# Re-ordering the transition from the MLP stage to the attention stage: later weight loads, values without a copy, the second sample's norm inside the MLP stage, the last tile's sums moved

## The diff under test

- Start-up: the wait for `up_lo_ready` stands ahead of the loads of the query, key, value and output weights.
- ScalarE runs a one-column `Exp` after the last `gelu`, ahead of the quantised tile's copy.
- The values of sample 0 are written straight to `v`, so `move_v(0)` is gone; GpSimd sets the constant columns of both `v` and `v_next`.
- The norm of sample 1 (`mean_squares_a(1)`, `rms_of_a(1)`, `normalise_a(1)`) stands inside the MLP of sample 7.
- The scales of the last tile are found at step 1 of `body(0)`, no longer in unit 7 of the MLP; `down` of tile 2 stands at step 1 and no longer at 0, `down` of tile 3 at step 8 (bank `T`) and no longer at 13 (bank `M[0]`), the two `centre` calls at steps 4 and 16, no longer 6 and 17. `norm_scale(LAST)` stands first in GpSimd's queue of `body(0)`.

```diff
@@ sync
         load_x(1)
         load_xt(1)
+        sp.wait_ge(up_lo_ready, 2 * DC)
         for n in (2 * G_QKVO, 2 * G_QKVO + 1):
             load_weights(n)
-        sp.wait_ge(up_lo_ready, 2 * DC)
@@ scalar
         for b in range(NB):
             body(b)
+        act.activation(ms[:, 1:2], ms[:, 0:1], ACT.Exp)
         copy_quant(LAST, 2)
@@ vector
-                if u % 2:
+                if u % 2 and (b, u) != (LAST, 7):
                     find_scales(b, u // 2)
@@ gpsimd
         def norm_scale(b):
             pool.wait_ge(mv_ready, b * 4 + 4)
+            wait(pool, xc_ready, b * 4)
@@ places
-    M_MS_1, M_NEGATE = (7, 3), (7, 6)
-
-    DOWN_2, QUANT_3, QT_3, DOWN_3, CENTRE = 0, 3, 6, 13, (6, 17)
+    M_MS_1, M_NORM_1, M_NEGATE = (6, 7), (7, 4), (7, 6)
+
+    DOWN_2, SCALES_3, QUANT_3, QT_3, DOWN_3, CENTRE = 1, 1, 3, 6, 8, (4, 16)
@@ weigh_values
                 if t == 0:
-                    pe.wait_ge(v_ready, b + 1)
+                    pe.wait_ge(*((v_ready, b) if b else (vn_ready, 2)))
@@ tensor body
                         if step == DOWN_3:
-                            claim(0, k.m_y, NB * 4)
-                            down(LAST, 3, M[0])
+                            claim("T", k.m_y, NB * 4)
+                            down(LAST, 3, T)
@@ copy_v
-                wait(act, v_ready, b)
+                wait(act, v_ready, b - 1)
                 if b == 0:
-                    act.wait_ge(set_ready, 2)
+                    act.wait_ge(set_ready, 4)
                 act.activation(
-                    v_next[:, 2 * i:2 * i + 2, 0:NH * VW]
+                    (v_next if b else v)[:, 2 * i:2 * i + 2, 0:NH * VW]
@@ vector body
-                    if step == 1 and attend:
+                    if step == 1 and attend and b:
                         move_v(b)
                     if b == 0:
                         if step == DOWN_2:
                             add_mlp(LAST, 2)
-                        if step == DOWN_3 + 1:
-                            add_mlp(LAST, 3, M[0])
+                        if step == SCALES_3:
+                            find_scales(LAST, 3)
+                        if step == DOWN_3:
+                            add_mlp(LAST, 3, T)
@@
-                        if step == 0:
+                        if step == 0 and b:
                             normalise_a(b + 1)
@@ vector attention
+                    if at == M_NORM_1:
+                        normalise_a(1)
@@ gpsimd body
                 if b == 0:
+                    norm_scale(LAST)
                     for n in range(6):
                         rest_weights(n, n + 3)
-                        if n == 2:
-                            norm_scale(LAST)
@@ gpsimd attention
                 if at == (5, "end"):
-                    rows = v_next[:, :, 0:NH * VW].rearrange("p t (h c) -> p t h c", c=VW)
-                    pool.memset(rows[:, :, :, DH:VW], 1.0).then_inc(set_ready, 1)
-                    pool.memset(v_next[:, :, NH * VW:VR], 1.0).then_inc(set_ready, 1)
+                    pool.wait_ge(k.m_wl, NB * 2)
+                    for to in (v, v_next):
+                        rows = to[:, :, 0:NH * VW].rearrange("p t (h c) -> p t h c", c=VW)
+                        pool.memset(rows[:, :, :, DH:VW], 1.0).then_inc(set_ready, 1)
+                        pool.memset(to[:, :, NH * VW:VR], 1.0).then_inc(set_ready, 1)
                 if at == (LAST, "bias"):
+                    rms_of_a(1)
                     pool.wait_ge(k.m_l0_up, NB * 2)
                     set_ones((2, 3))
-                if at == (LAST, "end"):
-                    rms_of_a(1)
```

More of the change, by code:

```diff
@@ L858, in vector @@
             body(b)
-        return add_mlp, centre
+        return add_mlp, centre, find_scales
     def gpsimd(pool, attention):
@@ L964, in adapter_and_mlp @@
     k.m_full, k.m_x1, k.m_x3, k.m_y, k.m_qt = full_ready, x1_ready, x3_ready, y_ready, qt_ready
+    k.m_wl = wl_ready
     k.m_prod, k.m_l0_up, k.m_wt_lo, k.m_value = prod_ready, l0_up, wt_lo_ready, value_mm
@@ L1789, in attention @@
                     negate_max(0, 0)
-            add_mlp, centre = mlp_vector(dve, attention)
+            add_mlp, centre, find_scales = mlp_vector(dve, attention)
             body(0, True, True, False, False)
```

## The program it belongs to

```python
# 1. adapter, whose weights depend on the sample (h = cond_256)
Wd_b = Wd + 0.1 * (h @ Wdd.T + bdd).reshape(B, 128, 256)
Wu_b = Wu + 0.1 * (h @ Wdu.T + bdu).reshape(B, 256, 128)
x = x + relu(x @ Wd_b.T + bd) @ Wu_b.T + bu
# 2. gated MLP, 1024 hidden columns, activations and down weights quantised
hn = x * (scale * rsqrt(mean(x * x) + 1e-6))
val, gate = split(hn @ up_w.T)
x = x + act_quant(val * gelu(gate)) @ weight_quant(down_w).T
# 3. conditioned layer norm
x = ((x - mean) * rsqrt(var + 1e-5) * weight + bias + tanh(h @ lin_w.T + lin_b)) * weight + bias
# 4. transformer: 16 heads of 16 columns, then a gated MLP of 1024
xa = gamma * rmsnorm(x) + beta
x = x + alpha * (softmax(0.25 * q @ k.T) @ v @ W_o.T)
x = x + alpha2 * ((silu(xc @ gate_w.T) * (xc @ hidden_w.T)) @ out_w.T + out_b)
```

## Baseline

| | before |
|---|---|
| median of 3 runs | 1166.57 us (1165.21 to 1167.39) |
| profiled execution, its own time | 1165.66 us |
| span of its trace | 1163.8 us |
| busy: TensorE (PE), VectorE (DVE), ScalarE (ACT), GpSimd (POOL) | 1080.0, 716.0, 637.1, 372.4 us |
| granted TensorE clock, mean over the span | 0.96 |
| wait of PE for the sum of tile 1 ahead of `down` of tile 2 (at 366.39 us) | 1.50 us |

### Its profile

One profiled execution on the slowest core, in us unless ns is written; L12 is line 12 of the kernel. 1 busy time (PEld: TensorE's weight loads), 2 busy tenths in 40 slices (PEclk: granted clock), 3 DMA queues, 4 the chain that ended last, 5 costly groups with the idle time before them and its releaser, 6 DMA issues.

```text
span 1163.8 us, 18652 instructions
## 1 busy us (share of the span) xinstructions
PE 1080.0 (93%) x6950; PEld 728.7 (63%) x6950; DVE 716.0 (62%) x1077; ACT 637.1 (55%) x992; POOL 372.4 (32%) x306
## 2 busy tenths in 40 slices
PE   5638999999998978999999999999999999989978
PEld 2117887787865423666566667666666657647768
DVE  1246877676577676666757665665666665664242
ACT  0205777767665665646645655654564664555431
POOL 0014457455430351312412332321331241223233
PEclk9758999999998889999999999999999999999989
DMA  9991111100321431321221121131132122100000
GB/s 331 407 279 37 37 37 37 38 19 35 93 55 37 146 91 29 109 56 28 84 69 50 65 74 44 38 120 37 38 105 60 29 83 71 50 10 2 10 10 19
DMA packets 49049, 86.37 MB, mean 74 GB/s; under 512 B 9024, under 2 KB 21312, under 8 KB 46720
## 3 DMA queue, kind: packets, MB, share of 16 engines
q1 hardware_dynamic: 44480, 80.99, 21.3%
q10 hardware_dynamic: 4480, 4.20, 1.5%
HBM read 61.82 MB, written 23.07 MB: 73 GB/s over the span
## 4 chain that ended last, share of the span: by engine, by line
PE 65%; DVE 3%; issue 3%; ACT 3%; POOL 1%; POOLq 0%; ACTq 0%; DVEq 0%
PE fill_pair L81 13%; PE bank L1260 11%; PE fill_pair L82 10%; PE fill_pair L83 10%; PE score_pair L1248 9%; PE score_pair L1229 5%; PE bank L1268 1%; DVE maxes L1656 1%; ACT probs L1505 1%; PE score_pair L81 1%; PE score_pair L82 1%; PE score_pair L83 1%; PE bank L1299 1%; PE bank L1184 1%; PE fill_pair L1279 1%
## 5 line engine op out<-in xcount | busy, mean ns | idle before, releaser
L1656 DVE TENSOR_REDUCE maxes<-score_pair 128x2 f32<-128x1024 f32 x244 | 299.0, 1225 | 213.2 <-PE score_pair L1229 212.2
L1505 ACT ACTIVATE probs<-score_pair 128x1024 f32<-128x1024 f32 x256 | 261.6, 1022 | 204.4 <-PE score_pair L1248 204.0
L1824 POOL TENSOR_TENSOR hid_lo<-full_c,hid_hi 128x512 fp32r<-128x512 f32 x64 | 83.3, 1301 | 267.0 <-ACT hid_hi L1535 267.0
L81 PE MATMUL fill_pair<-act_t_hi,wt_hi 128*128 128x256 f32 x512 | 156.7, 306 | 1.4 <-DVE act_t_hi L1633 1.4
L82 PE MATMUL fill_pair<-act_t_lo,wt_hi 128*128 128x256 f32 x512 | 145.2, 284 | 0.0
L83 PE MATMUL fill_pair<-act_t_hi,wt_lo 128*128 128x256 f32 x512 | 145.0, 283 | 0.0
L1260 PE MATMUL bank<-probs,v 128*32 128x512 f32 x1024 | 142.2, 628 | 0.3 <-issue 0.2
L1248 PE MATMUL score_pair<-stack_q,stack_k 49*128 49x512 f32 x512 | 130.2, 504 | 10.5 <-ACT probs L1505 9.5
L81 PEld LDWEIGHTS fill_pair<-act_t_hi,wt_hi 128*128 128x128 f32 x512 | 98.1, 192 | 59.8 <-issue 57.2
L1229 PE MATMUL score_pair<-stack_k,stack_q 48*128 48x512 f32 x488 | 102.9, 417 | 5.9 <-DVE maxes L1656 5.6
L81 PE MATMUL score_pair<-up_hi,h_hi 128*128 128x512 f32 x256 | 105.1, 410 | 2.5 <-POOL h_lo L863 2.5
(11 more groups left out here) (180 smaller groups left out, 2010.9 us busy)
## 6 DMA issues: line engine op xcount, KB each, us to landing
qk_scratch<-split SPq DMA_DIRECT2D x32, 512.0 KB, 2.8
stack_q<-qk_scratch SPq DMA_DIRECT2D x192, 64.0 KB, 2.2
stack_k<-qk_scratch SPq DMA_DIRECT2D x192, 64.0 KB, 2.2
stage<-wdd_t SPq DMA_DIRECT2D x8, 1024.0 KB, 9.2
stage<-wdu_t SPq DMA_DIRECT2D x8, 1024.0 KB, 11.7
xt<-x_t SPq DMA_DIRECT2D x8, 512.0 KB, 3.8
xres<-x SPq DMA_DIRECT2D x8, 512.0 KB, 6.1
wt_raw<-pieces SPq DMA_DIRECT2D x8, 512.0 KB, 4.8
```

Source lines behind the costliest of these rows:

```text
L81: pe.matmul(out, left[0], right[0], start=start, stop=False)
L1505: act.activation(probs[:, t % 2, 2 * jj:2 * jj + 2, :], ST[:, :, :], ACT.Exp, scale=DH ** -0.5).then_inc(exp_ready, 1)
L1656: dve.tensor_reduce(out[:, :, 4 * jj + t], pair[:, :, :], axis=AX.X, op=ALU.max).then_inc(max_ready, 1)
L1824: pool.tensor_tensor(out, value, hi, ALU.subtract)\
```

## Measured

Run time went down by 0.56%.

The changed kernel took 1159.44 us (median of 5 runs, 1156.13 to 1160.99) against 1165.21 us for the kernel before (5 runs, 1163.57 to 1167.39). The ratio is 0.9944, 95% interval 0.9928 to 0.9961: faster by 5.8 us, 0.56%. The prediction was 1162.6 us with a range of 1158.3 to 1166.3, so the time lies inside, nearer its fast end. (The prediction counted its 4.0 us from 1166.57 us, the median of the first three runs of the kernel before; the five runs have 1165.21 us.)

A forecast was written before the change was run, and what follows sets the result against it. TensorE bounds the kernel until the MLP-to-attention transition; then TensorE, VectorE and ScalarE wait for each other. Net 1.5 us from VectorE's queue plus 2.5 us for the clock gives 4.0 us: 1162.6 us, range 1158.3 to 1166.3.

The forecast's parts named there:

- Start-up does nothing: Start-up: moving the wait ahead of the weight loads gains nothing, since the wait is met already (66.53 against 73.18 us).
- VectorE's 1.87 us are all on the path: MLP-to-attention transition: VectorE loses the norm's four products (1.12 us) and the values' copy (0.75 us), all before the next maxima.
- The charge of 0.4 us: Last MLP sample: cost of the norm moved there, with VectorE busy 5.42 of 6 us; leaves 1.5 us of 1.87.
- The table load and the scales, priced at nothing: Transition: ScalarE's 1.28 us load runs beside VectorE's queue, not added; the 1.21 us scales' reduce moves later, removing nothing.
- The clock, half of 5 us: Some 20 us after the transition at clock 0.50: shorter waits may keep it up, 5 us at one half, so 2.5.
- the 1.5 us for VectorE's queue: Transition: what is left of VectorE's 1.87 us after charging 0.4 us for the norm in the last MLP sample.

## Review

### Why the prediction was right in its number and only half right in its reasons

**The main cause.** The gain comes from two places in the first attention stage, the one that also finishes the last MLP sample. TensorE is not full there and waits in turn for VectorE and ScalarE. The first place is its head: the exp table is loaded early, the scales of the last tile are found later, and the down product of tile 2 stands one step later. With these three alone on the kernel before, steps 0 to 8 went from 26.0 to 23.1 us and the time from 1166.05 to 1162.88 us (ratio 0.9978, 0.9955 to 1.0001); in the changed kernel these steps took 22.2 us, and the last 1.0 us of that is the norm and the copy that left the head, which the MLP stage pays back. The second place is the layer norm's `centre` of the last sample, one step earlier: its four passes now run while GpSimd stands still, 1.38 us instead of 3.42, and steps 16 to 31 went from 32.8 to 28.2 us. With this one call put back to step 17, these steps took 32.1 us and the changed kernel went from 1159.44 to 1162.14 us. In both places TensorE's clock also stayed at 1.00 for longer (0.76 and 0.87 instead of 0.50 in the two windows of the head, 1.00 instead of 0.91 from 400 to 420 us); that the shorter waits did this is plausible but not shown by itself.

**"Start-up does nothing": right for the wait, open for the time.** The wait that was moved had been met long before, and the weights are issued 0.42 us behind the load ahead of them (0.43 before). But in all five profiled kernels with the moved wait, the stretch from the first MLP product to the first down product took 23.9 to 24.1 us, and 23.0 us in all four without it; 12 or 13 products there took over 0.55 us each, against 7 or 8. The MLP began at 91.8 to 93.1 us with the moved wait and at 92.3 to 93.5 us without, so little of that 1.0 us was won ahead of it. The moved wait alone wasn't tried, and why more of the first products are slow is open.

**"VectorE's 1.87 us are all on the path": wrong.** The prediction took the four products of the norm (1.12 us) and the copy of the values (0.75 us) off the path and charged 0.4 us for the norm in the MLP stage, 1.5 us net. With both put back the kernel took 1159.21 us against 1159.44: together they are worth nothing that can be measured. The head does get longer, but by 1.0 us and not by 1.87, and the MLP stage gets 1.3 us shorter (272.2 to 270.9 us). Of these 1.3 us, 1.1 stand behind the first down product and are the price of the norm: from there to the first `scores_t` of body(0) it took 248.1 us in all four profiled kernels with the norm in the MLP stage and 247.0 to 247.2 us in all five without it. The charge of 0.4 us was too small and laid on the wrong engine: not only VectorE's products moved, but also ScalarE's squares for that norm, and these now stand ahead of a `gelu` of the MLP, which before started right behind the MLP's own squares (326.05 us) and after had to let the four squares pass. ScalarE's timeline after:

```profile
326.22 0.40 ACT L1456 ACTIVATE junk<-xres 128x256 bf16<-128x256 f32 x1
...
328.24 0.67 ACT L533 ACTIVATE gelu<-score_pair,rms 128x512 f32<-128x512 f32 x1
```

Behind that TensorE waits 0.90 us for ScalarE's scaled tile and 2.16 us for the maximum. The next rows are those two, TensorE's timeline after:

```profile
329.70 0.49 PE L1232 MATMUL fill_pair<-stack_k,stack_q 48*128 48x512 f32 x2 [0.90 <-ACT full L525]
334.34 0.50 PE L1232 MATMUL fill_pair<-stack_k,stack_q 48*128 48x512 f32 x2 [2.16 <-DVE maxes L1659]
```

Before, three waits of at most 1.1 us stood in this stage. The length of an operation on a busy engine was counted as a gain, although what ended TensorE's waits at the head was mainly the order of the work.

**The table load and the scales, priced at nothing: wrong.** The prediction set the 1.28 us of the table load aside because they run beside VectorE's queue, and said that the later scales remove nothing. But it is these moves, with tile 2's down product, that make the head shorter: the first two steps stand 2.10 us apart instead of 4.01, and putting them back took the median from 1159.44 to 1165.08 us. (Ten runs in two groups: the six below 1166 us have a median of 1162.7 us, the other four lie above 1171 us.) The rows of the kernel before hint at how the moves share this. The first `exp` ended 3.46 us behind the first `scores_t` and now ends 2.05 us behind it, so the table load did hold up the second `scores_t`; and TensorE stood 1.50 us ahead of tile 2's down product for a sum that came behind the scales' reduce (1.21 us) in VectorE's queue. Which of the three does most wasn't tried.

**The clock, half of 5 us: it was kept up for longer, but its size isn't settled.** From 367 to 374 us it was 0.76 and from 374 to 387 us 0.87, against 0.50 and 0.50. How much of the head's 3.9 us is clock and how much is shorter waits remains open. Filling TensorE's idle time with products of no use, on the kernel before, raised the clock to 0.69 and 0.91 in these windows and gained nothing in steps 0 to 8 (26.1 us), where the fillers cost time too; the kernel took 1170.65 us against 1165.42.

**What the prediction left out.** It didn't price the move of `centre` and of tile 3's down product at all. That part costs 3.3 us when put back (1162.73 us), of which the one step of `centre` explains 2.7; the remaining 0.6 us is too small for these runs to tell from nothing. The profile of before already showed it: four passes of 128x256 took 2.30 us in one call and 3.42 in the other, and GpSimd was busy beside both. In all profiled kernels the call took 1.37 or 1.38 us where GpSimd stood still and 2.30 to 3.42 us where it worked. In the kernel with the call at step 17, VectorE ran two passes, stood for 2.31 us, and went on 0.07 us after GpSimd's subtraction ended. The Trainium skill, page "SBUF — State Buffer", section "Terms", says that VectorE and GpSimd contend for one shared pair of ports, which one instruction holds to its end while "the loser **fully blocks**"; the trace agrees, with a stop of 2.31 us against a GpSimd operation of 2.36 us. The early call is no gain in itself: with it back at step 6 and 2.49 us long, steps 0 to 8 were still 22.2 us.

So the predicted 4.0 us came close to the measured 5.8 us in part by luck: the 1.5 us for VectorE's queue are worth nothing, and what won the time, the moves at the head (3.2 us alone on the kernel before) and the place of `centre` (2.7 us), had been priced at nothing or left out, unless part of it counts as the 2.5 us for the clock.

**The parts don't simply add.** The tail part (tile 3's down product at step 8 and `centre` at steps 4 and 16) alone on the kernel before gave 1158.78 to 1161.38 us in six runs and 1171.9 to 1174.72 us in four. The changed kernel with the old head did much the same (six up to 1165.52 us, four from 1171.0). The nine runs that had both the new head and the new place of `centre`, five of the changed kernel and four with norm and copy put back, all lay from 1156.13 to 1160.99 us. With 8 of 20 against 0 of 9, the new head seems to make the long fall of the clock rarer. It doesn't rule out a run as slow as those: with the new head, but tile 3 and `centre` put back, one run of ten took 1173.12 us. By which wait it would do so isn't shown: the execution that fell and the one that didn't had the same waits just ahead (0.82, 0.21 and 0.62 us; 0.82, 0.22 and 0.62 us).

### What to carry to other kernels

Before a busy time on VectorE is taken as given, its length should be compared with that of the same operation elsewhere in the trace: where it is longer by a GpSimd operation that runs beside it, moving it by one step into a gap of GpSimd can be worth more than taking work out (2.7 us by the medians against a net of nothing here). Work moved out of a stage that waits has to be charged on every engine that it moves with, also those that prepare it. In a stage that doesn't fill TensorE, one trace is one draw: ten runs of a kernel can hold two groups 10 us apart, and the profile shows only one of them.

### What the runs showed of the hardware that was not expected

- Two passes of VectorE ran at full speed, and the third waited for a whole GpSimd operation (2.31 us of standing, 2.36 us of operation). VectorE wasn't slowed; it was stopped.
- In this stage, where TensorE is busy 24.9 of 30 us at a clock of 0.94, the clock can stay low for a long time once it has fallen. In the profiled execution of the changed kernel with the old head it was 0.50 in the windows from 416 to 450 us, and in the windows from 420 to 450 us TensorE was busy for 27.7 of 30 us. The same 15 steps took 38.0 us there, with the clock at 0.50 for all but the first 5 us or so, and 28.2 us where it held, 9.8 us less. The Trainium skill, page "TensorE: Matmul & The Clock Gate", section "What's actually happening", describes the low level as the default from which activity releases the clock; here the clock wasn't released while TensorE was busy for 27.7 of 30 us, and the measurement decides.
- Products of no use don't hold the clock for free: with 24 of them in body(0)'s first steps the clock fell some 3 us later and those steps were no shorter (26.1 against 26.0 us), and the kernel was 5.2 us slower. In the profiled execution the loss stands in steps 16 to 31 (35.8 against 32.8 us), where there are no fillers; its cause is open.
